# Column tiles for the small products of a fused Mamba and attention kernel, separate search-key stores, and another order in one VectorE tick

**Profile.** How to read it: one execution, slowest core, us unless ns; L and a number is a source line. 1 busy time by engine, 2 the same in 40 slices (tenths; PEclk the granted TensorE clock), 3 DMA queues, 4 the chain that set the end, 5 groups by cost and what they waited for, 6 DMA issues and landing times. The chain is left out here.

```text
span 8053.8 us, 226290 instructions
## 1 busy us (share of the span) xinstructions
PE 7258.6 (90%) x84718; PEld 2577.4 (32%) x84718; DVE 6833.3 (85%) x11132; ACT 5958.7 (74%) x10582; POOL 3797.6 (47%) x4135
## 2 busy tenths in 40 slices
PE   9972379999999999999989999999999999999998
PEld 2321123333333333333333333333333333333343
DVE  2228899898989899898989899898989899899987
ACT  1114478788888788887878788787878888788875
POOL 0016555555555455555545455555545455555500
PEclk9985589999999999999999999999999999999999
DMA  9838888888888888888888888878887888888820
GB/s 151 133 89 215 218 208 206 206 206 205 202 210 203 208 198 209 207 203 206 200 196 200 203 205 207 209 201 208 202 207 204 203 205 205 204 209 205 201 54 17
DMA packets 886811, 1535.68 MB, mean 191 GB/s; under 512 B 409480, under 2 KB 459472, under 8 KB 885712
## 3 DMA queue, kind: packets, MB, share of 16 engines
q1 hardware_dynamic: 882640, 1520.79, 78.3%
q10 hardware_dynamic: 3072, 0.40, 0.0%
HBM read 1326.69 MB, written 176.95 MB: 187 GB/s over the span
## 5 line engine op out<-in xcount | busy, mean ns | idle before, releaser
L1321 POOL TENSOR_TENSOR hst<-hst,cbc 128x512 f32<-128x512 f32 x2048 | 2623.1, 1281 | 2322.8 <-DVE bank L1179 2295.9
L1193 DVE TENSOR_TENSOR_SCAN hst<-dA,carry,bank 128x512 f32<-128x512 f32 x1792 | 2286.0, 1276 | 4.9 <-DVE bank L1179 0.4
L1044 ACT ACTIVATE pr<-bank 128x512 f32<-128x512 f32 x4096 | 2224.3, 602 | 36.7 <-PE bank L920 34.5
L931 PE MATMUL bank<-pr,vt 128*32 128x512 f32 x16384 | 2128.5, 595 | 2.3 <-DVE accs L1278 1.5
L1050 ACT ACTIVATE dA<-lanes,small 128x512 f32<-128x512 f32 x2048 | 1497.2, 731 | 645.7 <-DMA lanes<-spread_d 595.7
L917 PE MATMUL bank<-s1q,s1k 128*32 128x512 bf16 x16384 | 1626.6, 383 | 249.3 <-ACT pr L1044 151.1
L853 PE MATMUL bank<-s1kx,s1q 128*32 128x512 bf16 x16384 | 1641.2, 386 | 151.7 <-DMA s1kx<-kx_d 102.1
L986 ACT ACTIVATE gains<-bank 128x512 f32<-128x512 f32 x2048 | 1219.7, 596 | 650.0 <-PE bank L853 570.8
L1179 DVE TENSOR_TENSOR bank<-lanes,bbc 128x512 f32<-128x512 f32 x2048 | 1510.1, 737 | 200.2 <-DMA lanes<-spread_d 119.1
L920 PE MATMUL bank<-t2q,t2k 128*32 128x512 bf16 x16384 | 1616.5, 381 | 0.0
L1131 DVE CUSTOM_DVE_ANT_0 gains<-bank,gains 128x512 f32<-128x512 f32 x2048 | 1403.3, 685 | 210.6 <-PE bank L853 196.3
(11 more groups left out here) (120 smaller groups left out, 5757.9 us busy)
## 6 DMA issues: line engine op xcount, KB each, us to landing
lanes<-spread_d SPq DMA_DIRECT2D x2048, 512.0 KB, 6.3
seqt<-seq_d SPq DMA_DIRECT2D x256, 128.0 KB, 4.8
spread_d<-dsp SPq DMA_DIRECT2D x128, 256.0 KB, 2.0
spread_d<-usp SPq DMA_DIRECT2D x128, 256.0 KB, 2.0
bbc<-bc_d SPq DMA_DIRECT2D x128, 256.0 KB, 3.4
cbc<-bc_d SPq DMA_DIRECT2D x128, 256.0 KB, 4.0
xpad<-in_x SPq DMA_DIRECT2D x64, 256.0 KB, 6.7
ypad<-ypad SPq DMA_DIRECT2D x128, 128.0 KB, 4.2
```

The costliest lines, as they stand in the source:

```text
L931: mm = nc.tensor.matmul(ACC[CH * h + o:CH * h + o + BLOCK, :], vt[:, t, o:o + BLOCK], pr[:, T % PRING, h, :], start=t == 0, stop=t == KT - ...
L1044: nc.scalar.activation(pr[:, T % PRING, h, :], bank_of(("S", T, h))[:], ACT.Exp).then_inc(S["p_full"], 1)
L1193: nc.vector.tensor_tensor_scan(hst[:, slot_of(T), :], dA[:, T % 2, :], DBU[:], carry[:, g:g + 1] if sl % CHUNKS else 0.0, ALU.mult, ALU.ad ...
L1321: nc.gpsimd.tensor_tensor(h, h, cbc[:, (T - 1) // GROUPS % 2, :], ALU.mult).then_inc(S["hc_in"], 1)
```

**Timings so far.**

- time, median of 3 runs: 8052.4 us (8051.38 to 8057.28)
- the profiled execution: its own time, its span: 8055.58 us, 8053.8 us
- granted TensorE clock, mean over the span: 0.964
- TensorE busy: 7258.6 us (90%)
- VectorE busy: 6833.3 us (85%)
- ScalarE busy: 5958.7 us (74%)
- GpSimd busy: 3797.6 us (47%)
- stretch 4000 to 4054 us, one chunk of 16 ticks: TensorE, VectorE, ScalarE busy: 51.88, 49.82, 44.61 us, clock 1.00, DMA share 0.88
- stretch 3000 to 3500 us: TensorE, VectorE, ScalarE busy: 472.67, 456.13, 411.04 us, clock 0.99, DMA share 0.83
- first and last wide `dt` product (L875): 568.7 and 7596.3 us
- `xin` and `z` together (L871, 4 instructions), begun at, next product begun at: 4035.74, 4036.80 us
- `xv` (L898, 8 instructions) begun at, next product begun at: 4021.61, 4022.70 us
- `en` (L903, 8 instructions) begun at, next product begun at: 4029.15, 4029.76 us

**Computes.**

```python
seq = leaky_relu(conv2d_3x3(leaky_relu(conv2d_3x3(x, w1, b1)), w2, b2))   # as (image, 4096, 64)
x, z = split(seq @ in_proj_w)                        # 128 + 128
x = silu(causal_conv1d(x) + conv1d_b)
dt, Bm, Cm = split(x @ x_proj_w)                     # 4 + 16 + 16
delta = softplus(dt @ dt_proj_w + dt_proj_b)
h = exp(delta * A) * h + (delta * x) * Bm            # scan over 4096 positions
y = ((h * Cm).sum(states) + x * D) * silu(z)
x1 = y @ out_proj_w                                  # (image, 64, 4096)
xc = w_cam @ x1;  out_c = softmax(xc @ xc.T) @ x1
q, k, v = w_q @ x1, w_k @ x1, w_v @ x1
out_s = softmax(q.T @ k) applied to v
out = x1 + w_bn @ concat([out_c, out_s])
```

**Change tried.**

`xin`, `z`, `dt`, `out`, `xv` and `res` become four products of 32 columns each, at four column positions of the array, and `en` two. The two transfers of `head` and `mid` into `kx_d` go from r = 14 to r = 12 on a semaphore of their own, `st_kx`, and the last quarter of the search keys is loaded two ticks earlier. In the tick r = 3 VectorE now does product, scan, summed states (`ysb`), maximum, where it did summed states, product, maximum, scan.

```diff
-SEARCH_LOAD = [SEARCH - KT + 8 * (p + 1) + 1 for p in range(QUARTERS - 1)] + [GROUPS]
+SEARCH_LOAD = [SEARCH - KT + 8 * (p + 1) + 1 for p in range(QUARTERS - 1)] + [GROUPS - 2]
...
+                            if r == 12:
+                                wait(sp, "mid_in", c)
+                                wait(sp, "head_in", c)
                                 for part, t in enumerate((head, mid)):
                                     issued(sp.dma_start(kx_d[bass.ds(i + a, 1), part].rearrange("a p l -> (a p) l")[:, cols],
-                                                        t[CH + QDIM:P, HALF:WIDE]), "st_split")
+                                                        t[CH + QDIM:P, HALF:WIDE]), "st_kx")
...
                                 full_wait(sp, ("max", (a - 1, QUARTERS - 1), 8 * p + 7))
-                                wait(sp, "st_split", CHUNKS * a + stored, 80)
+                                wait(sp, "st_kx", CHUNKS * a + stored, 32)
                                 load_search(a, cols, f"ld_kx{p}")
...
                         elif kind in ("xin", "z"):
                             wait(pe, f"seq{c % 2}", c, 32)
                             o = 0 if kind == "xin" else CH
-                            mm = nc.tensor.matmul(bank[:], win[o:o + CH, :], seqt[o:o + CH, c % 2, :],
-                                                  start=True, stop=True, tile_position=(o, 0))
+                            for b in range(0, P, BLOCK):
+                                mm = nc.tensor.matmul(bank[b:b + BLOCK, :], win[o:o + CH, b:b + BLOCK],
+                                                      seqt[o:o + CH, c % 2, :],
+                                                      start=True, stop=True, tile_position=(o, b))
                         elif kind == "dt":
                             wait(pe, "gated", c)
-                            mm = nc.tensor.matmul(bank[:], wdt[:], u[:, c % 2, :], start=True, stop=True)
+                            for o in range(0, P, BLOCK):
+                                mm = nc.tensor.matmul(bank[o:o + BLOCK, :], wdt[:, o:o + BLOCK], u[:, c % 2, :],
+                                                      start=True, stop=True, tile_position=(0, o))
...
                         elif kind == "xv":
                             taken(pe, ("out", c))
                             for t in range(4):
-                                mm = nc.tensor.matmul(bank[:, t * P:(t + 1) * P], x1c[:, c % 2, t * P:(t + 1) * P],
-                                                      wxv[:], start=True, stop=True)
+                                for o in range(0, P, BLOCK):
+                                    mm = nc.tensor.matmul(bank[o:o + BLOCK, t * P:(t + 1) * P],
+                                                          x1c[:, c % 2, t * P + o:t * P + o + BLOCK], wxv[:],
+                                                          start=True, stop=True, tile_position=(0, o))
                         elif kind == "en":
                             taken(pe, ("xv", c))
                             for t in range(4):
-                                mm = nc.tensor.matmul(bank[0:CH, 0:CH], xv[:, t, 0:CH], xv[:, t, 0:CH],
-                                                      start=t == 0, stop=t == 3)
+                                for o in (0, BLOCK):
+                                    mm = nc.tensor.matmul(bank[o:o + BLOCK, 0:CH], xv[:, t, o:o + BLOCK],
+                                                          xv[:, t, 0:CH], start=t == 0, stop=t == 3,
+                                                          tile_position=(0, o))
...
+                    def summed_states(c):
+                        full_wait(dve, ("y", c))
+                        full_wait(dve, ("out", c - 1))
+                        nc.vector.scalar_tensor_tensor(out=ysb[:], in0=u[:, c % 2, :], scalar=dskip, in1=bank_of(("y", c))[:],
+                                                       op0=ALU.mult, op1=ALU.add).then_inc(S["dve_took"], 1)
...
-                        c = sl - 1
-                        if sched.chunk(c) and r == 3:
-                            ...
...
-                        for e in ev:
-                            if e[0] == "max":
-                                small_use(e)
+                        burst = r == 3 and sched.chunk(sl - 1)
+                        if not burst:
+                            for e in ev:
+                                if e[0] == "max":
+                                    small_use(e)
...
+                        if burst:
+                            summed_states(sl - 1)
+                            for e in ev:
+                                if e[0] == "max":
+                                    small_use(e)
```

More of the change, by code:

```diff
@@ L567, in pipeline @@
                    dbu_in scan carried hc_in y2_in st_x1 kd_in head_in rest_in
-                   mid_in low_in st_bc ld_b ld_c abs_in st_split st_vt ring_full act_took dve_took p_full
+                   mid_in low_in st_bc ld_b ld_c abs_in st_kx st_split st_vt ring_full act_took dve_took p_full
                    pv den gathered total ld_kx0 ld_kx1 ld_kx2 ld_kx3 ld_k0 ld_k1 ld_k2 ld_k3 ld_q0 ld_q1 ld_q2 ld_q3 ld_x max_in
@@ L645, in span @@
                     for at, n in ((4, "y2_in"), (8, "st_x1"), (8, "kd_in"), (9, "head_in"),
-                                  (10, "rest_in"), (11, "mid_in"), (12, "low_in"), (14, "st_split"), (13, "st_vt")):
+                                  (10, "rest_in"), (11, "mid_in"), (12, "low_in"), (12, "st_kx"), (14, "st_split"), (13, "st_vt")):
                         if r == at:
@@ L772, in _ @@
                                 wait(sp, "pv", (T - 2,))
-                                wait(sp, "st_split", CHUNKS * a + stored, 80)
+                                wait(sp, "st_split", CHUNKS * a + stored, 48)
                                 wait(sp, "st_vt", CHUNKS * a + stored, 16)
@@ L783, in _ @@
                             full_wait(sp, ("S", last_tick((a - 1, q)), 1))
-                            wait(sp, "st_split", CHUNKS * a + 2 * q + 1, 80)
+                            wait(sp, "st_split", CHUNKS * a + 2 * q + 1, 48)
                             load_parts(a, s1q[:, q, :], 0, QUERY_PARTS, cols, f"ld_q{q}")
@@ L866, in small_use @@
                             taken(pe, ("mix", c[0]))
-                            mm = nc.tensor.matmul(bank[:], mixw[:], x1a[:], start=True, stop=True)
+                            for o in range(0, P, BLOCK):
+                                mm = nc.tensor.matmul(bank[o:o + BLOCK, :], mixw[:, o:o + BLOCK], x1a[:],
+                                                      start=True, stop=True, tile_position=(0, o))
                         elif kind in ("xin", "z"):
@@ L884, in small_use @@
                                 pe.wait_ge(S["y2_in"], due("y2_in", c))
-                            mm = nc.tensor.matmul(bank[:], wout[:], ysb[:], start=True, stop=True)
+                            for o in range(0, P, BLOCK):
+                                mm = nc.tensor.matmul(bank[o:o + BLOCK, :], wout[:, o:o + BLOCK], ysb[:],
+                                                      start=True, stop=True, tile_position=(0, o))
                         elif kind == "y":
@@ L1097, in _ @@
                             wait(act, "kd_in", c)
-                            wait(act, "st_split", c - 1, 80)
+                            wait(act, "st_split", c - 1, 48)
+                            wait(act, "st_kx", c - 1, 32)
                             nc.scalar.copy(head[CH:P, :], x1c[CH:P, c % 2, :]).then_inc(S["head_in"], 1)
@@ L1270, in _ @@
                                 dve.wait_ge(S["mid_in"], due("mid_in", c))
-                            wait(dve, "st_split", c - 1, 80)
+                            wait(dve, "st_split", c - 1, 48)
                             nc.vector.tensor_tensor(low[CH:P, :], rest[CH:P, 0:CHUNK], mid[CH:P, 0:CHUNK],
```

**After the run.** Faster: a run takes 1.8% less time than it did.

The changed kernel takes 7905.8 us (median of 4 runs, 7900.3 to 7914.7) against 8053.4 us before: ratio 0.9817, 95% interval 0.98 to 0.9834, so 148 us less. The profiled execution took 7914.66 us, its span 7912.9 us.

What follows compares the result with a forecast made beforehand. The prediction took TensorE to bound the tick and counted 100 us for the wide products, 80 for the keys and 10 for VectorE's order: 8052 - 190 = 7862 us. It predicted 7865 us, range 7785 to 7965 us.

Steps and rivals of the forecast that it cites:

- TensorE is what bounds the tick.: Long middle of the run: TensorE sets the pace, busy 51.88 us of a 54 us chunk, VectorE 49.82 us.
- The tiles, counted at 100 us, half of 195: Column tiles for the wide products: 1.5 us a chunk, about 195 us over 128 chunks, half counted as reaching the end.
- The price of a wide product among tiled ones: Changing to the wide form and back costs about 0.31 us at `dt`; the same for `out` and `xv`, half for `res`.
- `xin` with `z`, forecast to gain 0.3 us: Saves about 0.31 us like `dt`, if row halves still run side by side when cut in columns.
- Behind `dt` and `out` ... what is saved there turns into waiting.: ScalarE works without a gap there and TensorE idles 1.29 us for its exponentials, so savings there become waiting.
- The other half, from `xv`, `en`, `res`, counted as kept: The part of the wide products' 195 us saving that reaches the end, counted as half, 100 us.
- The keys, counted at 80 of 102 us: TensorE's 15 waits for the last search keys, 102.1 us; earlier stores and load gain 80, as other engines partly caught up.
- The order, counted at 10 us: Product and scan fill VectorE's 1.54 us idle for the sum of the states; TensorE doesn't wait for it, so only 10 us.
- The worst case: `xin`, `z` tiles in sequence (85 us), wide savings lost to ScalarE waits, key gain lost to scan transfers: 8090 us; slower 0.04.

**Why the time came out inside the range, though its largest term was wrong.**

The main cause of the measured gain is the separate store and earlier load of the last search keys, for which TensorE had waited 15 times, 6.8 us each. That part alone takes the kernel from 8042.5 to 7934.0 us, 108.5 of the 148 us; its three pieces (own semaphore, store two ticks earlier, load two ticks earlier) were not parted. VectorE's new order alone takes 24 us, to 8018.3 us. The column tiles alone take nothing: 8050.5 against 8042.5 us, ratio 1.0007 (0.9998 to 1.0017). The forecast of 7865 us was 41 us too low. That the time fell into the range is partly luck: the largest of three terms, 100 of 190 us, was worth nothing, and the other two, counted at 90 us, brought about 130 us.

- *"TensorE is what bounds the tick."* That step failed. It was read from busy times, 51.88 us of 54 against 49.82 us for VectorE. TensorE was busiest, but at two places of a chunk it is ScalarE that sets the time. One is r = 9 (the stretch from that tick's product with the values to the next tick's), where ScalarE loads two activation tables of 1.28 us each. The other is r = 15, where ScalarE waits for a 512 KB transfer of the scan's inputs and TensorE in some of the chunks waits for ScalarE. A faster product ahead of either place mostly waits longer there.
- *The tiles, counted at 100 us, half of 195.* The term that failed. The price of a wide product among tiled ones was right, 0.3 us for `dt`, `out`, `xv` and `res`, as starts in the trace after confirm; `en` gave 0.4 us where 0.2 was counted. `xin` with `z`, forecast to gain 0.3 us, gained nothing clear. The forecast's own terms add up to 1.6 us in a chunk, 204 us, and not to its 1.5 and 195; the tiles do take about 1.4 us of product time out of a chunk. But what was kept of it was nothing, not half.
- *"Behind `dt` and `out` ... what is saved there turns into waiting."* Right, but it went beyond zero. With all column tiles alone in the kernel before, 0.28 us were saved at r = 6 to 8 and 0.75 us lost at r = 9 to 11. TensorE's first wait there grew from 0.39 to about 0.65 us, and in 36 of 107 chunks its granted clock then fell to 1.2 GHz for about 3.4 us; before the change it never did at that place. Tiles for `dt` and `out` alone made the kernel 0.1% slower (8050.1 against 8040.6 us, ratio 1.0002 to 1.002). The forecast priced a wait and not what the clock does after it.
- *The other half, from `xv`, `en`, `res`, counted as kept.* It was given back too, most of it at r = 15: with these (and `xin`, `z`) tiled alone in the kernel before, the ticks 12 to 15 became 0.60 us shorter and the tick from 15 to 0 became 0.44 us longer, and the time stayed (8038.4 against 8040.6 us). In a chunk of that trace ScalarE waits 2.72 us for the scan's transfer, with the ReLU that frees TensorE's bank behind that wait. Two runs with each of these transfers halved, both with the new keys and order, bear this out: the same tiles then bring 87 us, 7812.1 to 7725.3 us. The pair with whole transfers and the new keys and order was not run. By the trace the transfers come late there since SyncE, which issues in program order, first waits for VectorE to make the next chunk's delta (586.9 us in 128 waits); no run moved that store, so this is not tested.
- *The keys, counted at 80 of 102 us.* The mechanism was right, the discount wrong: 108.5 us, more than the 93 us of idle time that went (102.1 to 9.0 us). The other engines did not use the stall to catch up: the chunk behind it was no shorter than the others (55.2 us). And behind nearly each stall TensorE ran about 4 us at half clock. From one `y` to the next, every eighth chunk took 62.9 us before and 54.7 us with this part.
- *The order, counted at 10 us.* It is 24 us (ratio 0.996 to 0.9979). The cause stays open. TensorE's wait for ScalarE's copy of the denominators lost as much (34.5 to 10.5 us in all), but with the column tiles alone it fell to 23.4 us without a gain; ScalarE's wait for the scan's transfers fell too, from 595.7 to 520.9 us.
- *The worst case.* It feared `xin` and `z` in sequence for 1.72 us. They take 1.02 us, so row halves still run side by side when cut in columns. The terms named for that case do not make its 8090 us either: with no gain from the wide products and none from the keys, 85 us on top of 8052 are 8137 us.

The parts multiply to 0.9863 x 1.0007 x 0.997 = 0.984, the whole has 0.9817 (0.98 to 0.9834). With the intervals of the parts the difference is within the noise, so a gain that comes only from the parts together is not shown.

Keys and order without any tiles was not run; their ratios multiply to 0.9833, at the edge of the interval of the whole change (0.98 to 0.9834), so by these runs the tiles add nothing clear to it. With the transfers of the scan halved, tiles for `xin`, `z`, `xv`, `en` and `res` are worth 1.1% (7812.1 to 7725.3 us), and those of `dt` and `out` on top cost about 1.0% (7725.3 against 7806.0 us, of different series).

**What to carry to other kernels.**

Ask at each product that is made shorter which wait comes next behind it, and whether it is the same engine's in every tick; an engine that is busy 95% of the time can still be paced by another's two waits in a chunk. A stall that recurs can be worth its whole idle time and what the clock loses behind it (here 108.5 us for 93 us of idle time), so look for one chunk in eight that is longer than the others before shaving products. Shortening work just ahead of a stall that stays can cost time, as `dt` and `out` did here.

**What the runs showed of the hardware that was not expected.**

- TensorE's granted clock fell to 1.2 GHz after short waits: about 0.65 and 1.29 us idle, one behind the other at r = 9, in 42 of 110 chunks of the changed kernel, and not once in 107 chunks of the kernel before, where the first of the two was 0.39 us as a rule. It stayed there for about 3.4 us. The length of the waits alone does not decide it: in the changed kernel the first was 0.67 us in the mean where the clock fell and 0.64 us where it did not, and with `dt` and `out` alone in tiles it was as long and the clock fell in 19 of 107 chunks. Half transfers made it more frequent with all products tiled (68 of 110) and left it rare with `dt` and `out` wide (1 of 110).
- A product that takes 64 rows between products that take 128 still pays for the change when its columns match: 1.02 us and 0.10 to 0.24 us on the product ahead of it, against 0.86 us for a full set of column tiles.
- The wide form costs 0.3 us a product in place, on both sides of it: 1.03 us for `dt` and 0.14 us on the product ahead, against 0.86 us in column tiles.
